# Second-layer experts of a two-layer vision tower: windows of 64 slots in place of windows of 128

## The chip, the cores and the metric

One core of a Trainium2 chip runs the whole program. The metric is the time on the device in microseconds (us). The engines are TensorE (PE; its weight loads are listed apart as PEld), VectorE (DVE), ScalarE (ACT), GpSimd (POOL) and SyncE (SP, which issues the transfers). The profile also gives the clock that TensorE was granted, as a share of 2.4 GHz.

## The reference, cut to what matters

Thirty-two images of 36 patches pass through a patch embedding, attention, a routed layer with 64 experts, a second attention, and the routed layer that is changed here. The tokens are 32 x 36 = 1152 vectors of 128 features.

```python
logits = xf @ gate_w.T                       # 8 experts
wts, idx = jax.lax.top_k(logits, 1)          # each token goes to one expert
wts = jax.nn.softmax(wts, axis=-1)
comb = jnp.einsum('nke,nk->ne', jax.nn.one_hot(idx, 8), wts)
h = jax.nn.silu(jnp.einsum('nd,eid->nei', xf, w1)) * jnp.einsum('nd,eid->nei', xf, w3)   # 512 inner
y = jnp.einsum('nei,edi->nd', h * comb[:, :, None], w2)
y = y + jax.nn.gelu(xf @ sw1.T, approximate=False) @ sw2.T     # shared expert
```

Only the chosen expert of a token matters, so the kernel sorts the tokens by expert and multiplies each stretch of the sorted row with the weights of its expert only. How many tokens each expert gets is known on the chip only.

## The kernel before, in words

Every engine runs its own program, written out by hand, and semaphores order them. The stages follow each other: patches and embedding, first attention, first router and sort, first experts with their spline tables, unsort, second attention, second router and sort, second experts, unsort, last norms, store.

The second sort is `route_and_sort(E1, 1, 1, ...)` on TensorE with `route(E1, 1, 1, INNER)` on VectorE. It counts the tokens of each of the 8 experts, gives each expert a start in a row of 1152 slots, and builds permutation matrices with which TensorE moves the tokens into sorted order. ScalarE copies the sorted tokens to `B[4]` (line 1225).

The second experts work in windows of 128 slots. Window k, for k = 0 to 7, is fixed: it begins where expert k begins and uses the weights of expert k. An expert with more than 128 tokens needs more windows, and since 1152 = 9 x 128, at most 8 (`NOV = NT - 1`) of these late windows can be needed. All 8 always run. For an unused one, its start is set to 1152, in the padding. `route` works out start and expert of each late window; the numbers end in `offs` and `ovx`. The engines load them into registers (`window_starts`, `late_weights`) and use them as addresses.

A window does this, all in f32:

- `up(k)` on PE (line 927): 4 pieces of w1 and 4 of w3, each a 128 x 128 weight that is loaded, then the window's slots as the moving operand. These are 8 matmuls with 8 different weights. For a late window the weights come from `ov1`, two buffers, filled by DVE (w1 and w3, line 1868) and ACT (w2, line 1249, `late_down`).
- `silu(k)` on ACT (line 1233) reads the four w1 products from PSUM.
- DVE multiplies them with the four w3 products into `gg` (line 1873).
- `down(k)` on PE (line 939): 4 matmuls with the four pieces of w2, summed in PSUM.
- `result(k)` on ACT (line 1242) copies the sum to `B[5]` at the window's start. What a window computes behind its own expert's tokens is overwritten by a later window.

TensorE's order is up(0), then up(k) and down(k-1) for k = 1 to 15, then down(15). While `up(k)` runs, ACT and DVE make `gg` of window k-1. `up(k)` waits for `g_done` of window k-2 and, for late windows, for `ov_up_ready`. TensorE loads four starts at k = 0, 4, 8, 12; ACT does so as well. DVE and ACT load all 8 late places at once, DVE ahead of the loop, ACT at the first late window.

Behind the loop TensorE transposes the results (line 601), makes the last three tiles of the shared expert (line 899), and unsorts (line 570). Line 661 is the helper `mm` of the second attention, which has matmuls of 64 and 65 moving columns with a 128 x 128 weight each.

Of the kernel before, what the change touches and what calls it, by code (L numbers as in the profile page):

```python
# [41 lines left out]
INNER = 512  # L42
NOV = NT - 1
GRP = 4
# [4 lines left out]
         ("slot", N), ("tile_end", 8), ("expert1", E0), ("invnorm", 1), ("sin_scale", 1), ("sin_bias", 1), ("kcol", 1), ("k128", 1),  # L49
# [16 lines left out]
def vit_kernel(nc, A, out, stop=99, dbg=None):  # L66
    with ExitStack() as ctx:
# [20 lines left out]
        W1 = E1 * INNER  # L88
        w1, w3, w2 = regW[:, 0:W1], regW[:, W1:2 * W1], regW[:, 2 * W1:3 * W1]
# [38 lines left out]
        ovx = sb("ovx", [128, NOV], I32)  # L128
# [36 lines left out]
        ov1 = regW[:, 13312:16384].rearrange("p (u w i) -> p u w i", u=2, w=3)  # L165
        sh_early = regA[:, 7808:7808 + 6 * 128]
# [184 lines left out]
        def _(pe):  # L351
# [157 lines left out]
            def route_and_sort(E, r, dup, meanwhile=lambda n: None):  # L509


                pe.wait_ge(S["oh_ready"], r + 1)
# [16 lines left out]
                for j in range(NT):  # L529
                    if j == 3:  # L530
                        pe.wait_ge(S["route_cols"], r + 1)
                        o = 512
                        late, late128, last_slot = small[0:E, 3:4], small[0:E, 4:5], small[0:E, 5:6]
                        nc.tensor.matmul(ps[0:NOV, o:o + E], late.to_broadcast([E, NOV]), C["triI"][0:E, 0:E], start=True, stop=True)
                        nc.tensor.matmul(ps[0:NOV, o + 64:o + 64 + E], late.to_broadcast([E, NOV]), tri, start=True, stop=True)
                        nc.tensor.matmul(ps[0:NOV, o + 128:o + 128 + E], last_slot.to_broadcast([E, NOV]), I[0:E, 0:E],
                                         start=True, stop=False)
                        post(nc.tensor.matmul(ps[0:NOV, o + 128:o + 128 + E], late128.to_broadcast([E, NOV]), tri,
                                              start=False, stop=True), "late_ps")
                    if j == 6:  # L540
                        pe.wait_ge(S["pair_cols"], r + 1)
                        for c in range(2):
                            last = nc.tensor.matmul(ps[0:1, 512 + c * 128:512 + c * 128 + NOV], small[0:NOV, 9 + c:10 + c],
                                                    I[0:NOV, 0:NOV], start=True, stop=True)
# [14 lines left out]
                    post(last, "perm_used")  # L559
# [389 lines left out]
            pe.wait_ge(S["y1_copied"], E1 + NOV)  # L949
# [9 lines left out]
        def _(act):  # L959
# [269 lines left out]
            def silu(k):  # L1229
# [3 lines left out]
                post(nc.scalar.activation(sg[:, k % 2, :], ps[:, (k % 2) * 1024:(k % 2) * 1024 + 512], ACT.Silu), "silu_done")  # L1233

            def result(k):

                if k % 4 == 0:
                    starts[:] = window_starts(act, k, 4)
# [13 lines left out]
            for k in range(1, E1 + NOV):  # L1252
# [4 lines left out]
            result(E1 + NOV - 1)  # L1257
# [68 lines left out]
        def _(dve):  # L1326
# [177 lines left out]
            def route(E, r, dup, weight):  # L1504
                M = dup * E
                dve.wait_ge(S["rank_ps"], r + 1)
# [11 lines left out]
                step(nc.vector.tensor_scalar(k64[0:E, 0, 0:8], C["tile_end"][0:E, :], small[0:E, 0:1], None, ALU.is_lt, ALU.add,  # L1518
                                             accum_out=small[0:E, 3:4]))
                step(nc.vector.tensor_scalar(small[0:E, 4:5], small[0:E, 3:4], 128.0, None, ALU.mult))  # L1520
                done(dve, nc.vector.tensor_scalar(small[0:E, 5:6], small[0:E, 2:3], -128.0, None, ALU.add), "route_cols")
# [3 lines left out]
                kc = C["kcol"][0:NOV, :]  # L1525
                o = 512
                in_k = k64[0:NOV, 0, 0:E]
                step(nc.vector.tensor_scalar(in_k, ps[0:NOV, o:o + E], kc, None, ALU.is_le))
                step(nc.vector.scalar_tensor_tensor(in_k, ps[0:NOV, o + 64:o + 64 + E], kc, in_k, ALU.is_le, ALU.subtract))
                step(nc.vector.scalar_tensor_tensor(k64[0:NOV, 1, 0:E], ps[0:NOV, o + 128:o + 128 + E], C["k128"][0:NOV, :], in_k,  # L1530
                                                    ALU.subtract, ALU.mult, accum_out=small[0:NOV, 11:12]))
                step(nc.vector.scalar_tensor_tensor(k64[0:NOV, 2, 0:E], C["expert1"][0:NOV, 0:E], 1.0, in_k, ALU.mult, ALU.mult,
                                                    accum_out=small[0:NOV, 12:13]))

                step(nc.vector.tensor_scalar(small[0:NOV, 8:9], small[0:NOV, 12:13], 0.0, float(N), ALU.is_equal, ALU.mult))
                step(nc.vector.tensor_tensor(small[0:NOV, 10:11], small[0:NOV, 11:12], small[0:NOV, 8:9], ALU.add))
                step(nc.vector.tensor_scalar(small[0:NOV, 8:9], small[0:NOV, 12:13], 1.0, 0.0, ALU.subtract, ALU.max))
                done(dve, nc.vector.tensor_scalar(small[0:NOV, 9:10], small[0:NOV, 8:9], float(weight), None, ALU.mult), "pair_cols")
# [3 lines left out]
                nc.vector.tensor_copy(offs[0:1, E:E + NOV], ps[0:1, 640:640 + NOV])  # L1542
                done(dve, nc.vector.tensor_copy(ovx[0:1, :], ps[0:1, 512:512 + NOV]), "pairs_ready")
# [318 lines left out]
            places = late_weights(dve, 0, NOV, (E1 - 1) * INNER)  # L1862
            for k in range(E1 + NOV):
                if E1 <= k + 1 < E1 + NOV:
# [8 lines left out]
                post(nc.vector.tensor_tensor(gg[:, k % 2, :], ps[:, (k % 2) * 1024 + 512:(k % 2) * 1024 + 1024], sg[:, k % 2, :],  # L1873
# [12 lines left out]
def pack(a):  # L1886
# [79 lines left out]
    c["k128"] = i * 128  # L1966
    c["one"] = i * 0 + 1
# [21 lines left out]
```

## Time and profile before

| | us |
|---|---|
| median of 3 runs | 657.07 (656.57 to 658.59) |
| the profiled execution | 658.49 |
| its span in the trace | 656.7 |
| windows of the second experts, start to last result | 584.9 to 629.3 |

The page gives for each engine the busy time and its share of the span, and the span in 40 slices of 16.4 us, among them a line with the granted clock in tenths. The slices from 36 on are the second experts and what follows.

| 584.9 to 630.5 us | busy us |
|---|---|
| PE | 44.60 of 45.60 |
| PEld | 44.23 |
| DVE | 19.29 |
| ACT | 18.95 |

A matmul in f32 stands as two records in the trace, so `up` has 16 records and `down` 8. A record's duration holds its way through the array. Matmuls overlap in that, so the pace is read from the distance between starts.

### The profile page before, as it was taken

What the parts mean: (1) busy time and instruction counts of PE and PEld (TensorE: products, weight loads), DVE (VectorE), ACT (ScalarE), POOL (GpSimd) and SP (SyncE); (2) the same over time, 40 slices, a digit from 0 to 9 for tenths busy, and PEclk for the clock granted to TensorE, in tenths of its full rate; (3) what the DMA queues carried; (4) which work ended last, traced back from release to release, by engine and by line L of the source; (5) the groups of instructions that cost most, each with busy time, mean ns of one, the idle gap of its engine ahead of it and who ended that gap; (6) DMA issues with size and microseconds to landing.
All of it is one profiled execution on the core that took longest, in us unless ns stands there. A gap on an engine that the chain in (4) does not pass through costs nothing.

```text
span 656.7 us, 10114 instructions
## 1 busy us (share of the span) xinstructions
PE 491.2 (75%) x3838; PEld 360.6 (55%) x3838; DVE 417.0 (63%) x1046; ACT 219.6 (33%) x406; POOL 54.7 (8%) x88
## 2 busy tenths in 40 slices
PE   4966355378578776988987877986934977989996
PEld 2543244336512275865543445664922967579996
DVE  0458665687679947464489996898496252523474
ACT  0127702235374324123435444334004012133530
POOL 0010011103000000132000000001020010010002
PEclk9989555579979979798999997997556577799999
DMA  8991000000020000000000000000000350000000
GB/s 313 439 295 40 0 0 1 0 1 1 1 97 1 0 1 1 1 1 1 2 1 1 2 1 1 1 2 0 1 0 0 145 200 41 1 1 2 1 1 37
DMA packets 5152, 26.94 MB, mean 41 GB/s; under 512 B 753, under 2 KB 3057, under 8 KB 4209
## 3 DMA queue, kind: packets, MB, share of 16 engines
q1 hardware_dynamic: 5104, 26.30, 11.1%
q8 instruction: 31, 0.51, 0.3%
q14 instruction: 17, 0.13, 0.1%
HBM read 25.70 MB, written 0.59 MB: 40 GB/s over the span
## 4 chain that ended last, share of the span: by engine, by line
PE 46%; DVE 36%; issue 9%; ACT 5%; POOL 2%; DMA 1%; DVEq 1%; ACTq 0%; POOLq 0%; SPq 0%
PE ps L570 6%; PE ps L661 6%; PE ps L927 4%; PE ps L360 4%; DVE lower L1717 4%; PE ps L677 4%; DVE k L1715 4%; PE ps L556 3%; DVE regA L1641 3%; PE ps L678 3%; DVE regA L1589 2%; PE ps L939 2%; PE ps L593 2%; PE ps L899 2%; POOL rstd L1273 1%
## 5 line engine op out<-in xcount | busy, mean ns | idle before, releaser
L1641 DVE SCALAR_TENSOR_TENSOR regA<-ps,regW 128x384 f32<-128x384 f32 x96 | 49.0, 552 | 19.1 <-ACT regW L1109 18.3
L677 PE MATMUL ps<-regW 128*128 128x384 f32 x96 | 44.3, 544 | 10.4 <-DVE regA L1641 7.5
L1109 ACT ACTIVATE regW<-ps 128x384 f32<-128x384 f32 x48 | 23.6, 492 | 82.1 <-PE ps L678 82.1
L1300 POOL TENSOR_TENSOR rstd<-rstd,mhalf 128x1 f32<-128x1 f32 x36 | 21.4, 593 | 314.2 <-DVE rstd L1562 314.2
L678 PE MATMUL ps<-regW 128*128 128x384 f32 x96 | 41.5, 516 | 0.0
L1623 DVE COPY_PREDICATED regA<-masks,ps 128x768 f32<-128x768 uint8 x45 | 40.5, 985 | 0.2 <-DVE ball L1610 0.2
L593 PE MATMUL ps<-ball,regW 128*128 x256 | 33.2, 293 | 9.0 <-DVE ball L1627 6.1
L593 PEld LDWEIGHTS ps<-ball,regW 128*128 128x128 f32 x256 | 32.1, 205 | 10.3 <-issue 10.2
L624 PE MATMUL ps<-ohs,regA 128*128 128x384 bf16 x96 | 25.1, 344 | 15.3 <-ACT ball L1080 9.8
L1067 ACT ACTIVATE ball<-ps 128x128 f32 x80 | 22.2, 278 | 38.2 <-PE ps L593 19.7
L360 PE MATMUL ps<-regA,tokw 128*128 128x432 f32 (+1 forms) x72 | 26.7, 533 | 9.5 <-DMA regA<-in_patches 9.5
L556 PE MATMUL ps<-ball 128*128 128x384 bf16 x162 | 29.8, 341 | 4.7 <-DVE ball L1497 4.7
L927 PE MATMUL ps<-ball,regW 128*128 x256 | 31.1, 275 | 1.8 <-ACT ball L1225 1.8
L1717 DVE TENSOR_TENSOR lower<-lower,k 128x30 f32<-128x30 f32 (+14 forms) x90 | 29.9, 332 | 3.1
L1589 DVE COPY regA<-ps 128x128 f32 x64 | 18.7, 292 | 20.2 <-PE ps L593 11.4
L1715 DVE TENSOR_TENSOR k<-lower 128x30 f32<-128x30 f32 (+14 forms) x90 | 30.3, 336 | 1.9
L1873 DVE TENSOR_TENSOR regA<-ps,regA 128x512 f32<-128x512 f32 x16 | 11.1, 692 | 31.9 <-ACT regA L1233 31.9
L927 PEld LDWEIGHTS ps<-ball,regW 128*128 128x128 f32 x256 | 29.8, 192 | 2.2 <-issue 2.2
L677 PEld LDWEIGHTS ps<-regW 128*128 128x128 f32 x96 | 15.6, 198 | 21.7 <-DVE regA L1641 13.7
L678 PEld LDWEIGHTS ps<-regW 128*128 128x128 f32 x96 | 19.3, 201 | 13.9 <-issue 2.1
L694 PEld LDWEIGHTS ps<-regA 128*32 128x32 f32 x1152 | 18.5, 115 | 15.3 <-issue 10.9
L360 PEld LDWEIGHTS ps<-regA,tokw 128*128 128x128 f32 x72 | 14.6, 205 | 20.5 <-issue 18.7
(293 smaller groups left out, 1021.1 us busy)
## 6 DMA issues: line engine op xcount, KB each, us to landing
regW<-in_w SPq DMA_DIRECT2D x3, 2048.0 KB, 7.5
regW<-in_wd SPq DMA_DIRECT2D x1, 4096.0 KB, 20.2
regW<-in_wu SPq DMA_DIRECT2D x1, 4096.0 KB, 26.9
regA<-in_patches SPq DMA_DIRECT2D x2, 1296.0 KB, 10.6
regA<-in_tab SPq DMA_DIRECT2D x2, 1024.0 KB, 14.4
regW<-in_qkw SPq DMA_DIRECT2D x1, 1544.0 KB, 6.8
regA<-in_patches SPq DMA_DIRECT2D x1, 972.0 KB, 15.1
cst<-in_consts SPq DMA_DIRECT2D x1, 941.5 KB, 9.7
```

The costliest lines, as they stand in the source:

```text
L360: last = nc.tensor.matmul(ps[:, (2 * g + far) * 512:(2 * g + far) * 512 + w], tokw[:, k * 256 + far * 128:k * 256 + far * 128 + 128], patc ...
L556: last = nc.tensor.matmul(ps[:, 1536 + g * 512:1536 + g * 512 + 384], part[:, j * 128:(j + 1) * 128], perms[j % 2][:, g * 384:(g + 1) * 38 ...
L570: last = nc.tensor.matmul(ps[:, o:o + 128], unperm[s_][:, i * 128:(i + 1) * 128], yrows[:, s_, :], start=(s_ == 0), stop=(s_ == NT - 1))
L593: last = nc.tensor.matmul(ps[:, o:o + 128], wt, B[4][:, bass.ds(at[i], 128)], start=True, stop=True)
L661: return nc.tensor.matmul(ps[:, o:o + n], lhsT, rhs, start=True, stop=True)
L677: nc.tensor.matmul(unit_at(n, 0, 384), w[:, HD + 1:TURNS], x, start=True, stop=True)
L678: post(nc.tensor.matmul(unit_at(n, 1, 384), w[:, 0:2 * HD], x, start=True, stop=True), "unit_ps")
L927: last = nc.tensor.matmul(ps[:, o:o + 128], wt, B[4][:, bass.ds(starts[k % 4], 128)], start=True, stop=True)
L1623: post(nc.vector.copy_predicated(dst, m[:, c * 384:(c + 1) * 384].unsqueeze(1).to_broadcast([128, 2, 384]), src), "tab_used")
L1641: ins = nc.vector.scalar_tensor_tensor(featT[:, r % 6, low, :, 0 if side else 33:32 if side else 65], unit_at(n, 1, 384).rearrange("p (c t ...
L1715: own(nc.vector.tensor_tensor(t, lower3[:, j + 1:32, j:j + 1].to_broadcast([128, n, j]), lower3[:, j:j + 1, 0:j].to_broadcast([128, n, j]) ...
L1717: own(nc.vector.tensor_tensor(rows_, rows_, t, ALU.add))
```

## The change

The second layer's windows have 64 slots (`W1 = 64`). There are 8 fixed ones, and `NOV1 = 1152 / 64 - 1 = 17` late ones, so 25 in all (`WINDOWS`). `up` has the same 8 matmuls for each window and `down` the same 4, each with 64 moving columns in place of 128. `silu` and the multiplication have 256 columns in place of 512, `result` has 64 in place of 128. The late weights are copied as before, 512 columns at a time, for 17 windows in place of 8. Registers for late places are loaded four at a time by DVE and ACT, at windows 8, 12, 16, 20 and 24; starts are loaded at 0, 4, ... 24. The second route compares with 17 half ends in place of 8 ends, and works on 17 rows; two constants are added (`half_end`, 17 columns, and `k64`, 1 column). The first layer's windows stay at 128 slots and `NOV` = 8 late ones.

```diff
+W1, NOV1 = 64, N // 64 - 1
...
+        WINDOWS = E1 + NOV1
...
             def up(k):
                 if k % 4 == 0:
-                    starts[:] = window_starts(pe, k, 4)
+                    starts[:] = window_starts(pe, k, min(4, WINDOWS - k))
...
-                        o = (k % 2) * 1024 + v * 512 + c * 128
+                        o = (k % 2) * 1024 + v * 512 + c * W1
                         wt = w[:, k * INNER + c * 128:k * INNER + (c + 1) * 128] if k < E1 else ov1[:, k % 2, v, c * 128:(c + 1) * 128]
-                        last = nc.tensor.matmul(ps[:, o:o + 128], wt, B[4][:, bass.ds(starts[k % 4], 128)], start=True, stop=True)
+                        last = nc.tensor.matmul(ps[:, o:o + W1], wt, B[4][:, bass.ds(starts[k % 4], W1)], start=True, stop=True)
...
-                    last = nc.tensor.matmul(ps[:, 2048 + (k % 2) * 512:2176 + (k % 2) * 512], wt, gg[:, k % 2, c * 128:(c + 1) * 128],
+                    last = nc.tensor.matmul(ps[:, 2048 + (k % 2) * 512:2048 + (k % 2) * 512 + W1], wt, gg[:, k % 2, c * W1:(c + 1) * W1],
...
-            for k in range(1, E1 + NOV):
+            for k in range(1, WINDOWS):
                 up(k)
                 down(k - 1)
-            down(E1 + NOV - 1)
+            down(WINDOWS - 1)
...
-                post(nc.scalar.activation(sg[:, k % 2, :], ps[:, (k % 2) * 1024:(k % 2) * 1024 + 512], ACT.Silu), "silu_done")
+                post(nc.scalar.activation(sg[:, k % 2, 0:4 * W1], ps[:, (k % 2) * 1024:(k % 2) * 1024 + 4 * W1], ACT.Silu), "silu_done")
...
-                post(nc.scalar.activation(B[5][:, bass.ds(starts[k % 4], 128)], ps[:, 2048 + (k % 2) * 512:2176 + (k % 2) * 512],
+                post(nc.scalar.activation(B[5][:, bass.ds(starts[k % 4], W1)], ps[:, 2048 + (k % 2) * 512:2048 + (k % 2) * 512 + W1],
...
-                if k == E1:
-                    places[:] = late_weights(act, 0, NOV, (E1 - 1) * INNER)
-                post(nc.scalar.activation(ov1[:, k % 2, 2, :], w2[:, bass.ds(places[k - E1], INNER)], ACT.Copy), "ov_down_ready")
+                if k % 4 == 0:
+                    places[:] = late_weights(act, k - E1, min(4, WINDOWS - k), (E1 - 1) * INNER)
+                post(nc.scalar.activation(ov1[:, k % 2, 2, :], w2[:, bass.ds(places[k % 4], INNER)], ACT.Copy), "ov_down_ready")
...
             def route(E, r, dup, weight):
                 M = dup * E
+                width, late_n = (128, NOV) if r == 0 else (W1, NOV1)
+                ends = C["tile_end" if r == 0 else "half_end"]
...
-                step(nc.vector.tensor_scalar(k64[0:E, 0, 0:8], C["tile_end"][0:E, :], small[0:E, 0:1], None, ALU.is_lt, ALU.add,
+                step(nc.vector.tensor_scalar(k64[0:E, 0, 0:late_n], ends[0:E, :], small[0:E, 0:1], None, ALU.is_lt, ALU.add,
                                              accum_out=small[0:E, 3:4]))
...
-            places = late_weights(dve, 0, NOV, (E1 - 1) * INNER)
-            for k in range(E1 + NOV):
-                if E1 <= k + 1 < E1 + NOV:
-
+            for k in range(WINDOWS):
+                if E1 <= k + 1 < WINDOWS:
+
+                    if (k + 1) % 4 == 0:
+                        places = late_weights(dve, k + 1 - E1, min(4, WINDOWS - k - 1), (E1 - 1) * INNER)
                     dve.wait_ge(S["up_ps"], k)
                     for v, w in enumerate((w1, w3)):
-                        last = nc.vector.tensor_copy(ov1[:, (k + 1) % 2, v, :], w[:, bass.ds(places[k + 1 - E1], INNER)])
+                        last = nc.vector.tensor_copy(ov1[:, (k + 1) % 2, v, :], w[:, bass.ds(places[(k + 1) % 4], INNER)])
...
-                post(nc.vector.tensor_tensor(gg[:, k % 2, :], ps[:, (k % 2) * 1024 + 512:(k % 2) * 1024 + 1024], sg[:, k % 2, :],
+                post(nc.vector.tensor_tensor(gg[:, k % 2, 0:4 * W1], ps[:, (k % 2) * 1024 + 512:(k % 2) * 1024 + 512 + 4 * W1], sg[:, k % 2, 0:4 * W1],
                                              ALU.mult), "g_done")
```

## Rows read from the trace of the kernel before

**Rows 1.** The page: span, PE's busy line, the granted clock in 40 slices.

```profile
span 656.7 us, 10114 instructions
...
PE 491.2 (75%) x3838; PEld 360.6 (55%) x3838; DVE 417.0 (63%) x1046; ACT 219.6 (33%) x406; POOL 54.7 (8%) x88
...
PEclk9989555579979979798999997997556577799999
```

**Rows 2.** Windows by stage: stretch, its us, busy us per engine (records), clock, DMA.

```profile
540.00:584.90 44.90, 36.40 (x246) 26.78 (x246) 18.86 (x59) 8.44 (x11) 3.73 (x5) 0.77 0.08 32
584.90:630.50 45.60, 44.60 (x395) 44.23 (x396) 19.29 (x37) 18.95 (x41) 0.18 (x1) 1.00 0.01 2
630.50:656.70 26.20, 20.77 (x187) 20.58 (x185) 15.76 (x54) 2.62 (x3) 5.21 (x9) 0.99 0.06 23
```

**Rows 3.** Chain that ended last, in order of time: start, us, what, records.

```profile
584.30 0.61 issue
584.92 3.83 PE ps L927 x32
588.75 0.89 PE ps L939 x8
589.64 1.79 PE ps L927 x16
...
626.31 0.61 ACT regA L1233
...
626.94 0.70 DVE regA L1873
...
627.68 1.17 PE ps L939 x8
```

**Rows 4.** By line at full clock: duration min/median/max (ns), first and last start.

```profile
L661 PE MATMUL ps<-ohs,regW x16: 275/275/294, 448.9 to 450.6; 128*128 128x64 f32 x16
...
L927 PE MATMUL ps<-ball,regW x16: 275/275/275, 594.8 to 596.5; 128*128 x16
```

**Rows 5.** Groups of ACT and DVE in the expert stage: busy, mean ns, idle before.

```profile
L1873 DVE TENSOR_TENSOR regA<-ps,regA 128x512 f32<-128x512 f32 x16 | 11.1, 692 | 31.9 <-ACT regA L1233 31.9
L1233 ACT ACTIVATE regA<-ps 128x512 f32<-128x512 f32 x16 | 9.6, 597 | 17.5 <-PE ps L927 17.4
L1868 DVE COPY regW<-regW 128x512 f32 x16 | 6.0, 418 | 0.0
L1249 ACT ACTIVATE regW<-regW 128x512 f32 x8 | 5.0, 623 | 0.7 <-issue 0.7
L1242 ACT ACTIVATE ball<-ps 128x128 f32 x16 | 4.4, 278 | 7.2 <-PE ps L939 7.2
```

**Rows 6.** Timelines: a narrow DVE operation, the first late copy, one route step.

```profile
448.48 0.28 DVE L1748 TENSOR_TENSOR HB<-ps,HA 128x128 f32<-128x128 f32 x1
...
606.84 0.63 ACT L1249 ACTIVATE regW<-regW 128x512 f32 x1 [0.70 <-issue]
...
569.37 0.20 DVE L1518 TENSOR_SCALAR_CACHE_REDUCE k<-cst,small 8x8 f32<-8x8 f32 x1
```

**Rows 7.** 64-column matmuls of the second attention: timeline row, row by line.

```profile
448.90 1.97 PE L661 MATMUL ps<-ohs,regW 128*128 128x64 f32 x16 [1.47 <-DVE HB L1748]
...
L661 PE MATMUL ps<-tokw,regW x16: 421/421/421, 511.3 to 514.5; 128*128 128x64 f32 x16
```

**Rows 8.** Windows: stretches at either clock, columns as in rows 2.

```profile
447.80:451.00 3.20, 2.10 (x19) 2.13 (x20) 3.06 (x8) 0.13 (x1) 1.43 (x2) 1.00 0.00 0
451.20:458.40 7.20, 2.75 (x14) 2.56 (x12) 6.75 (x19) 3.36 (x4) 1.01 (x2) 0.50 0.00 0
...
509.20:529.50 20.30, 20.30 (x93) 19.69 (x92) 6.12 (x21) 0.49 (x1) 0.00 (x0) 0.50 0.51 205
541.50:550.00 8.50, 8.50 (x40) 8.50 (x41) 2.76 (x11) 0.00 (x0) 1.79 (x4) 0.50 0.22 94
550.20:552.60 2.40, 2.31 (x21) 2.12 (x19) 0.00 (x0) 0.05 (x1) 0.00 (x0) 1.00 0.00 0
...
583.20:584.90 1.70, 0.00 (x0) 0.00 (x0) 0.00 (x0) 1.68 (x2) 1.62 (x1) 1.00 0.00 0
```

More of the change, by code:

```diff
@@ L48 @@
 CONST = [("ident", 128), ("maskimg", PI), ("maskU", 32), ("maskT", 32), ("triS", 128), ("triI", 128),
-         ("slot", N), ("tile_end", 8), ("expert1", E0), ("invnorm", 1), ("sin_scale", 1), ("sin_bias", 1), ("kcol", 1), ("k128", 1),
+         ("slot", N), ("tile_end", 8), ("half_end", NOV1), ("expert1", E0), ("invnorm", 1), ("sin_scale", 1), ("sin_bias", 1), ("kcol", 1), ("k128", 1), ("k64", 1),
          ("slotcol", NT), ("keybias", E0), ("prefer", E1), ("one", 1), ("from_cell", GRID)]
@@ L87, in vit_kernel @@
         wd, wu = regW[:, 0:E0 * 128], regW[:, E0 * 128:]
-        W1 = E1 * INNER
-        w1, w3, w2 = regW[:, 0:W1], regW[:, W1:2 * W1], regW[:, 2 * W1:3 * W1]
+        WF = E1 * INNER
+        w1, w3, w2 = regW[:, 0:WF], regW[:, WF:2 * WF], regW[:, 2 * WF:3 * WF]
         gate = sb("gate", [128, E1])
@@ L127, in vit_kernel @@
         offs = sb("offs", [128, E0 + NOV], I32)
-        ovx = sb("ovx", [128, NOV], I32)
+        ovx = sb("ovx", [128, NOV1], I32)
         hb = sb("hb", [128, 2, 128])
@@ L509, in route_and_sort @@
             def route_and_sort(E, r, dup, meanwhile=lambda n: None):
+                late_n = NOV if r == 0 else NOV1
                 pe.wait_ge(S["oh_ready"], r + 1)
@@ L533, in route_and_sort @@
                         late, late128, last_slot = small[0:E, 3:4], small[0:E, 4:5], small[0:E, 5:6]
-                        nc.tensor.matmul(ps[0:NOV, o:o + E], late.to_broadcast([E, NOV]), C["triI"][0:E, 0:E], start=True, stop=True)
-                        nc.tensor.matmul(ps[0:NOV, o + 64:o + 64 + E], late.to_broadcast([E, NOV]), tri, start=True, stop=True)
-                        nc.tensor.matmul(ps[0:NOV, o + 128:o + 128 + E], last_slot.to_broadcast([E, NOV]), I[0:E, 0:E],
+                        nc.tensor.matmul(ps[0:late_n, o:o + E], late.to_broadcast([E, late_n]), C["triI"][0:E, 0:E], start=True, stop=True)
+                        nc.tensor.matmul(ps[0:late_n, o + 64:o + 64 + E], late.to_broadcast([E, late_n]), tri, start=True, stop=True)
+                        nc.tensor.matmul(ps[0:late_n, o + 128:o + 128 + E], last_slot.to_broadcast([E, late_n]), I[0:E, 0:E],
                                          start=True, stop=False)
-                        post(nc.tensor.matmul(ps[0:NOV, o + 128:o + 128 + E], late128.to_broadcast([E, NOV]), tri,
+                        post(nc.tensor.matmul(ps[0:late_n, o + 128:o + 128 + E], late128.to_broadcast([E, late_n]), tri,
                                               start=False, stop=True), "late_ps")
@@ L542, in route_and_sort @@
                         for c in range(2):
-                            last = nc.tensor.matmul(ps[0:1, 512 + c * 128:512 + c * 128 + NOV], small[0:NOV, 9 + c:10 + c],
-                                                    I[0:NOV, 0:NOV], start=True, stop=True)
+                            last = nc.tensor.matmul(ps[0:1, 512 + c * 128:512 + c * 128 + late_n], small[0:late_n, 9 + c:10 + c],
+                                                    I[0:late_n, 0:late_n], start=True, stop=True)
                         post(last, "pairs_ps")
@@ L944, in _ @@
             up(0)
-            for k in range(1, E1 + NOV):
+            for k in range(1, WINDOWS):
                 up(k)
                 down(k - 1)
-            down(E1 + NOV - 1)
-            pe.wait_ge(S["y1_copied"], E1 + NOV)
+            down(WINDOWS - 1)
+            pe.wait_ge(S["y1_copied"], WINDOWS)
             columns_to_rows(1)
@@ L1232, in silu @@
                     act.wait_ge(S["g_done"], k - 1)
-                post(nc.scalar.activation(sg[:, k % 2, :], ps[:, (k % 2) * 1024:(k % 2) * 1024 + 512], ACT.Silu), "silu_done")
+                post(nc.scalar.activation(sg[:, k % 2, 0:4 * W1], ps[:, (k % 2) * 1024:(k % 2) * 1024 + 4 * W1], ACT.Silu), "silu_done")
             def result(k):
                 if k % 4 == 0:
-                    starts[:] = window_starts(act, k, 4)
+                    starts[:] = window_starts(act, k, min(4, WINDOWS - k))
                 act.wait_ge(S["y1_ps"], k + 1)
@@ L1241, in result @@
                     act.wait_ge(S["y1_copied"], k)
-                post(nc.scalar.activation(B[5][:, bass.ds(starts[k % 4], 128)], ps[:, 2048 + (k % 2) * 512:2176 + (k % 2) * 512],
+                post(nc.scalar.activation(B[5][:, bass.ds(starts[k % 4], W1)], ps[:, 2048 + (k % 2) * 512:2048 + (k % 2) * 512 + W1],
                                           ACT.Copy), "y1_copied")
             def late_down(k):
-                if k == E1:
-                    places[:] = late_weights(act, 0, NOV, (E1 - 1) * INNER)
-                post(nc.scalar.activation(ov1[:, k % 2, 2, :], w2[:, bass.ds(places[k - E1], INNER)], ACT.Copy), "ov_down_ready")
+                if k % 4 == 0:
+                    places[:] = late_weights(act, k - E1, min(4, WINDOWS - k), (E1 - 1) * INNER)
+                post(nc.scalar.activation(ov1[:, k % 2, 2, :], w2[:, bass.ds(places[k % 4], INNER)], ACT.Copy), "ov_down_ready")
             silu(0)
-            for k in range(1, E1 + NOV):
+            for k in range(1, WINDOWS):
                 silu(k)
                 result(k - 1)
-                if E1 <= k + 1 < E1 + NOV:
+                if E1 <= k + 1 < WINDOWS:
                     late_down(k + 1)
-            result(E1 + NOV - 1)
+            result(WINDOWS - 1)
             rows_out(1)
@@ L1516, in route @@
                 perm_to(r, 0, 3)
-                step(nc.vector.tensor_scalar(k64[0:E, 0, 0:8], C["tile_end"][0:E, :], small[0:E, 0:1], None, ALU.is_lt, ALU.add,
+                step(nc.vector.tensor_scalar(k64[0:E, 0, 0:late_n], ends[0:E, :], small[0:E, 0:1], None, ALU.is_lt, ALU.add,
                                              accum_out=small[0:E, 3:4]))
-                step(nc.vector.tensor_scalar(small[0:E, 4:5], small[0:E, 3:4], 128.0, None, ALU.mult))
-                done(dve, nc.vector.tensor_scalar(small[0:E, 5:6], small[0:E, 2:3], -128.0, None, ALU.add), "route_cols")
+                step(nc.vector.tensor_scalar(small[0:E, 4:5], small[0:E, 3:4], float(width), None, ALU.mult))
@@ L1522, in route @@
+                done(dve, nc.vector.tensor_scalar(small[0:E, 5:6], small[0:E, 2:3], -float(width), None, ALU.add), "route_cols")
                 perm_to(r, 3, 5)
                 dve.wait_ge(S["late_ps"], r + 1)
-                kc = C["kcol"][0:NOV, :]
+                kc = C["kcol"][0:late_n, :]
                 o = 512
-                in_k = k64[0:NOV, 0, 0:E]
-                step(nc.vector.tensor_scalar(in_k, ps[0:NOV, o:o + E], kc, None, ALU.is_le))
-                step(nc.vector.scalar_tensor_tensor(in_k, ps[0:NOV, o + 64:o + 64 + E], kc, in_k, ALU.is_le, ALU.subtract))
@@ L1530, in route @@
[L1530 to L1535, printed above, removed]
@@ L1536, in route @@
-                step(nc.vector.tensor_tensor(small[0:NOV, 10:11], small[0:NOV, 11:12], small[0:NOV, 8:9], ALU.add))
-                step(nc.vector.tensor_scalar(small[0:NOV, 8:9], small[0:NOV, 12:13], 1.0, 0.0, ALU.subtract, ALU.max))
-                done(dve, nc.vector.tensor_scalar(small[0:NOV, 9:10], small[0:NOV, 8:9], float(weight), None, ALU.mult), "pair_cols")
+                in_k = k64[0:late_n, 0, 0:E]
+                step(nc.vector.tensor_scalar(in_k, ps[0:late_n, o:o + E], kc, None, ALU.is_le))
@@ new lines, in route @@
+                step(nc.vector.scalar_tensor_tensor(in_k, ps[0:late_n, o + 64:o + 64 + E], kc, in_k, ALU.is_le, ALU.subtract))
+                step(nc.vector.scalar_tensor_tensor(k64[0:late_n, 1, 0:E], ps[0:late_n, o + 128:o + 128 + E], C["k128" if r == 0 else "k64"][0:late_n, :], in_k,
+                                                    ALU.subtract, ALU.mult, accum_out=small[0:late_n, 11:12]))
+                step(nc.vector.scalar_tensor_tensor(k64[0:late_n, 2, 0:E], C["expert1"][0:late_n, 0:E], 1.0, in_k, ALU.mult, ALU.mult,
+                                                    accum_out=small[0:late_n, 12:13]))
@@ new lines, in route @@
+                step(nc.vector.tensor_scalar(small[0:late_n, 8:9], small[0:late_n, 12:13], 0.0, float(N), ALU.is_equal, ALU.mult))
+                step(nc.vector.tensor_tensor(small[0:late_n, 10:11], small[0:late_n, 11:12], small[0:late_n, 8:9], ALU.add))
+                step(nc.vector.tensor_scalar(small[0:late_n, 8:9], small[0:late_n, 12:13], 1.0, 0.0, ALU.subtract, ALU.max))
+                done(dve, nc.vector.tensor_scalar(small[0:late_n, 9:10], small[0:late_n, 8:9], float(weight), None, ALU.mult), "pair_cols")
@@ L1541, in route @@
                 nc.vector.tensor_copy(offs[0:1, 0:E], srow[0:1, 0:E])
-                nc.vector.tensor_copy(offs[0:1, E:E + NOV], ps[0:1, 640:640 + NOV])
-                done(dve, nc.vector.tensor_copy(ovx[0:1, :], ps[0:1, 512:512 + NOV]), "pairs_ready")
+                nc.vector.tensor_copy(offs[0:1, E:E + late_n], ps[0:1, 640:640 + late_n])
+                done(dve, nc.vector.tensor_copy(ovx[0:1, 0:late_n], ps[0:1, 512:512 + late_n]), "pairs_ready")
                 if r == 0:
@@ L1861, in _ @@
             dve.wait_ge(S["in_ffn2"], 48)
[L1862 to L1864 removed]
+            for k in range(WINDOWS):
+                if E1 <= k + 1 < WINDOWS:
+                    if (k + 1) % 4 == 0:
+                        places = late_weights(dve, k + 1 - E1, min(4, WINDOWS - k - 1), (E1 - 1) * INNER)
                     dve.wait_ge(S["up_ps"], k)
                     for v, w in enumerate((w1, w3)):
[L1868 removed]
+                        last = nc.vector.tensor_copy(ov1[:, (k + 1) % 2, v, :], w[:, bass.ds(places[(k + 1) % 4], INNER)])
                     post(last, "ov_up_ready")
@@ L1966, in pack @@
     c["k128"] = i * 128
+    c["half_end"] = np.broadcast_to(np.arange(1, NOV1 + 1) * W1, (128, NOV1))
+    c["k64"] = i * W1
     c["one"] = i * 0 + 1
```

## The prediction

> **What bounds the kernel now.** I read the page first: TensorE is busy 75% of the span, and its clock is full in the last quarter [rows 1]. That is an average, so I then cut the span by stage. The stage of the second experts takes 45.6 us; TensorE is busy 44.6 of them, its weight loads 44.2, DVE and ACT 19 each, at a granted clock of 1.00 [rows 2]. The chain of waits says the same: after 0.61 us in which only registers are loaded it is nothing but `up` (16 records, 1.79 us) and `down` (8 records, 0.89 us) in turn. A window costs 2.68 us, with no step of ACT or DVE between them until the last window [rows 3]. So TensorE alone sets this stage. The question for each window is what bounds TensorE inside it: the moving columns, which the change halves, or the 128 x 128 weight that is loaded for every matmul, which it leaves.
>
> **The price of a record.** With 128 moving columns 16 records of L927 start from 594.8 to 596.5, so 1.7 / 15 = 0.113 us apart. With 64 moving columns, the same f32, a fresh 128 x 128 weight for each matmul and the same clock, 16 records of L661 start from 448.9 to 450.6: again 0.113 us apart [rows 4]. The chain gives the finer figure, 1.79 / 16 = 0.112 us [rows 3]. Halving the columns buys nothing; the load sets the pace. PEld is busy as long as PE in both stretches [rows 2, 8]. I take 0.112 us for a record of the changed kernel. The lower end would be a pace that follows the columns, 0.056 us, for which no row speaks.
>
> The Trainium skill, TensorE: Matmul & The Clock Gate, section LDWEIGHTS, speaks against the change: a weight load takes time by its own columns, here 128, whatever streams afterwards. The row agrees in kind, since the pace stays 0.113 us at 64 columns. The page's section on the back-to-back issue gap has instead about 60 cycles for a matmul of 1 to 64 columns, without loads. An estimate by that is 2 x 60 / 2.4 GHz = 50 ns a record and a stage shorter by some 13 us; that is the rival of the other sign below.
>
> **Part by part, at full clock.**
> 1. Windows. Before: 16 x 2.68 = 42.9 us. After: 25 x 2.68 = 67.0 us. It is all on the path: +24.1 us. The slots multiplied fall from 2048 to 1600, but the records rise from 384 to 600, and it is records that cost.
> 2. The last window's tail. Here ACT and DVE do stand on the path: 0.61 and 0.70 us, then `down` [rows 3]. ACT takes 597 ns for 512 columns and 278 for 128 [rows 5], so 0.83 ns a column; with 256 columns 0.38 us, -0.21. DVE takes 692 ns for 512 [rows 5] and 280 for 128 [rows 6], so 1.07 ns a column; with 256 columns 0.42 us, -0.27. The last copy of 64 columns saves 0.05. Together -0.5 us. In all other windows these steps are hidden behind 1.79 us of the next `up`.
> 3. Late copies. 17 windows in place of 8, still 512 columns each: two of 418 ns on DVE and one of 623 ns on ACT [rows 5]. A late window then holds 0.84 + 0.42 = 1.26 us of DVE and 0.62 + 0.38 + 0.23 = 1.23 us of ACT. Both lie below 2.68 us: nothing. They would show only if the pace of TensorE fell below 1.3 us a window.
> 4. Registers. ACT's first late copy had 0.70 us of waiting for its registers in front of it [rows 6]; now five such groups stand on ACT, five on DVE, and TensorE loads starts seven times in place of four. Queued behind ACT's load is `silu` of the next window, and behind that `gg` and `down`. ACT's window with both kinds of load is 1.23 + 0.70 + about 0.70 = 2.6 us, just under 2.68. For TensorE the loads at windows 4, 8 and 12 cost nothing in the chain, which is an even beat behind the first 0.61 us [rows 3]. I take nothing. The upper bound is three more on TensorE at 0.61 and four more on DVE or ACT at 0.70, all uncovered: +4.6 us. Below nothing there is no reason.
> 5. Route. The step on 17 in place of 8 half ends took 0.20 us with 8 [rows 6], and the casts and small matmuls widen likewise; they run beside the sort, which is matmuls of 384 columns on TensorE. Nothing; at most 0.2 us. The 18 constant columns are loaded with the rest ahead of everything; 0 to 0.1 us.
> 6. What follows (transposes, shared expert, unsort, norms) is as before, 26.2 us [rows 2].
>
> Sum: +24.1 - 0.5 = +23.6 us. On the profiled execution, 658.5 = 656.7 of span and 1.8 around it, that gives 682.1. This execution is 1.4 over the median of the runs, so on the median of 657.1 I have **680.7 us**. With the register loads, the route and 0.5% of run-to-run spread this case reaches from 678 to 687.
>
> **Rivals.**
>
> *The clock falls inside the stage.* Only the clock can turn this into something larger. At 448.90, after 1.47 us of idle, a stretch of 64-column matmuls began at full clock and ran without a gap [rows 7]. About 2.2 us later the clock had gone to 0.50 [rows 8], though TensorE had not rested in between. From 509.2 to 529.5 it was busy throughout, with such narrow matmuls nearly all of the time, and stayed at 0.50 [rows 8]. There 16 records start 511.3 to 514.5, 0.213 us apart [rows 7]. Wide ones differ: 8.5 us of 128-column matmuls from 541.5 on were followed by full clock [rows 8]. The changed stage starts like the stretch at 448.9: 1.7 us of idle from 583.2 on [rows 8], full clock before it, then narrow matmuls. If it falls there, nothing in the stage brings it back. Then about 1.6 us of the stage run full (half way between falling at once and about 3 us in), which is 14 records; the other 586 take 0.213 us: 124.8 us. Against 42.9 that is +83.5. Behind the stage the first wide matmuls still run at 1.2 GHz. The stretch from 541.5 lost half of 8.5 us in this way; I take 3.5 us (2 to 5). Sum +83.5 + 3.5 - 0.5 = +86.5, or 743.6 us, 737 to 750. For it: the stretch at 448.9 is the nearest row there is. Against it: that stretch ended in a stage with long rests, and in the expert stage TensorE rests at the start only; with 128 columns the same 1.7 us of idle did not cost the clock [rows 3, 8]. The idle just before the narrow matmuls is what they have in common, and whether it weighs enough depends on where it falls against whatever sets the clock, which the rows don't give. The section on depth-cycling of the same page of the Trainium skill says that short rests between groups of matmuls can make the clock swing; by that this would be the case.
>
> *The pace follows the columns* (the other side). If a record cost under 42.9 / 600 = 0.072 us, the kernel would be faster. At half of 0.112, 0.056 us (DVE with 1.26 us a window still fits), a window would take 24 x 0.056 = 1.34 us, the stage 33.6, and the whole 657.1 - 9.3 - 0.5 = 647 us. The place is PEld: its loads would have to run faster than the 0.113 us at which they pace both shapes [rows 4]. Nothing speaks for it except that L661 reads fixed addresses and L927 reads a register.
>
> *Feeding breaks* (the change doesn't keep TensorE fed). If each register group on DVE or ACT stopped TensorE and the clock fell only late or for a part of the stage, times lie between 687 and 737. The even beat of the windows before, late ones included, speaks against it.
>
> **How the numbers follow.** Full clock throughout: 0.56. Clock falls at the start: 0.36. Between the two: 0.05. Pace by columns: 0.03. The forecast is the likeliest, 680.7 us, its own range 678 to 687. The range for 8 in 10 has to take in both large cases, since the first alone leaves 0.44 out: 677 to 750. Faster or slower by 0.3% is about what a measurement of this kernel can tell from no change. Only the pace by columns is faster, 0.03; to land within 0.3% the pace would have to be near 0.072 us by chance, 0.01; slower 0.96.
>
> **What would show it.** In the changed kernel's chain, `up` should again be 16 records in 1.79 us and `down` 8 in 0.89, 25 times, with no ACT or DVE piece until the end; the stage's row should show 600 records and a clock of 1.00; the last window's ACT and DVE pieces should be near 0.38 and 0.42 us. If a window takes 5.1 us at a clock of 0.50, the clock rival holds. If `up` takes under 1.2 us, my reading that the load sets the pace is wrong. Pieces of ACT, DVE or issue at windows 8, 12, 16, 20 and 24 would mean that registers cost what I put at nothing.

## The result, and the profile after

| | before | changed |
|---|---|---|
| median of the runs, us | 657.15 (656.57 to 658.59, 4 runs) | 741.96 (741.09 to 742.32, 4 runs) |
| span of the profiled execution | 656.7 | 740.3 |
| ratio | 1 | 1.1285 (1.1264 to 1.1306) |

The change costs 84.8 us, not the 23.6 that I forecast. The time lies in the stated range, at the place of the first rival (743.6 us), which I had held for less likely than the other case.

The page of the changed kernel, which answers to [rows 1]. In the slices of the experts' stage the granted clock is 5 where it was 9.

```profile
span 740.3 us, 10704 instructions
...
PE 575.2 (78%) x4054; PEld 444.5 (60%) x4054; DVE 423.1 (57%) x1073; ACT 225.8 (31%) x433; POOL 54.5 (7%) x88
...
PEclk9997555698897979999998897555577855555569
```

TensorE has 216 records more, as the sum said (600 - 384), and is busy for 84 us more. The chain of waits of the changed kernel, in order of time (it answers to [rows 3]):

```profile
583.67 1.14 ACT ball L1228
584.80 0.58 issue
585.39 4.59 PE ps L930 x32
589.98 1.71 PE ps L942 x8
591.69 3.41 PE ps L930 x16
595.10 1.71 PE ps L942 x8
...
704.33 3.41 PE ps L930 x16
707.74 3.43 PE ps L942 x16
...
711.56 2.18 PE ps L604 x9
```

A window takes 3.41 + 1.71 = 5.12 us in an even beat, where it took 2.68. There is no piece of ACT, DVE or register loading between the first window and the last. So TensorE was fed all the time, and the late copies and registers cost nothing on the path. What changed is the price of a record, 0.213 us. The stretches of the same stage, windows view, columns as in [rows 2]:

```profile
567.80:583.60 15.80, 15.80 (x110) 9.82 (x108) 7.68 (x24) 1.30 (x2) 0.00 (x0) 1.00 0.00 0
583.70:585.30 1.60, 0.00 (x0) 0.00 (x0) 0.00 (x0) 1.58 (x2) 1.52 (x1) 1.00 0.00 0
585.40:588.10 2.70, 2.70 (x24) 2.70 (x25) 0.17 (x1) 1.08 (x2) 0.17 (x1) 1.00 0.02 6
588.20:711.50 123.30, 122.95 (x577) 122.76 (x576) 25.08 (x64) 24.16 (x66) 0.00 (x0) 0.50 0.00 1
711.60:714.40 2.80, 2.80 (x14) 2.80 (x15) 2.80 (x5) 0.62 (x1) 0.00 (x0) 0.50 0.02 6
714.50:737.90 23.40, 20.41 (x183) 20.21 (x182) 12.85 (x49) 1.90 (x3) 5.20 (x9) 1.00 0.00 1
```

Read downwards: full clock and full work in the sort; 1.6 us without a single record; 2.7 us of narrow matmuls at full clock, without a gap; then half clock for 123 us in which TensorE is busy for 122.95. The clock comes back 2.9 us after the transposes (line 604) have begun, when the 128-column matmuls of the shared expert run.

The account: from the first `up` to the end of the last `down` it is 711.16 - 585.39 = 125.8 us, where before it was 628.85 - 584.92 = 43.9, so +81.8. What follows takes 29.1 us in place of 27.8, +1.3, since it begins at half clock. The stage began 0.5 us later. Together 83.6, the difference of the spans. The route isn't the reason for the later start: a kernel below with the same route began its stage at 584.75.

The groups of the stage show what the smaller terms measured (to [rows 5]):

```profile
L1874 DVE COPY regW<-regW 128x512 f32 x34 | 12.8, 420 | 0.4
L1879 DVE TENSOR_TENSOR regA<-ps,regA 128x256 f32<-128x256 f32 x25 | 10.6, 425 | 106.0 <-ACT regA L1236 106.0
L1252 ACT ACTIVATE regW<-regW 128x512 f32 x17 | 10.6, 623 | 1.4 <-issue 1.4
L1236 ACT ACTIVATE regA<-ps 128x256 f32<-128x256 f32 x25 | 9.6, 384 | 64.1 <-PE ps L930 64.1
L1245 ACT ACTIVATE ball<-ps 128x64 f32 x25 | 5.6, 223 | 35.4 <-PE ps L942 35.4
```

`silu` at 256 columns takes 384 ns and the multiplication 425, near the 0.38 and 0.42 us that I had worked out. ACT's five register groups idle it for 1.4 us in all, off the path.

### The profile page after: what moved, and what is told of

Read it like the earlier page. It is cut to its first block, busy times and chain, and to the rows that moved or that the text cites. A ratio compares the mean times of both kernels' runs of the same rounds, so it can differ in the third digit from the quotient of the medians.

```text
span 740.3 us, 10704 instructions
## 1 busy us (share of the span) xinstructions
PE 575.2 (78%) x4054; PEld 444.5 (60%) x4054; DVE 423.1 (57%) x1073; ACT 225.8 (31%) x433; POOL 54.5 (7%) x88
## 4 chain that ended last, share of the span: by engine, by line
PE 52%; DVE 32%; issue 7%; ACT 4%; POOL 2%; DMA 1%; DVEq 1%; ACTq 0%; POOLq 0%; SPq 0%
PE ps L930 11%; PE ps L942 6%; PE ps L573 5%; PE ps L664 5%; PE ps L362 4%; DVE lower L1722 3%; PE ps L680 3%; DVE k L1720 3%; PE ps L559 3%; DVE regA L1646 3%; PE ps L681 3%; DVE regA L1594 2%; DVE regA L1628 2%; PE ps L596 2%; PE ps L902 2%
## 5 line engine op out<-in xcount | busy, mean ns | idle before, releaser
L930 PE MATMUL ps<-ball,regW 128*128 x400 | 87.9, 412 | 1.8 <-ACT ball L1228 1.8
L930 PEld LDWEIGHTS ps<-ball,regW 128*128 128x128 f32 x400 | 85.7, 324 | 2.1 <-issue 2.1
L1879 DVE TENSOR_TENSOR regA<-ps,regA 128x256 f32<-128x256 f32 x25 | 10.6, 425 | 106.0 <-ACT regA L1236 106.0
L1112 ACT ACTIVATE regW<-ps 128x384 f32<-128x384 f32 x48 | 23.6, 491 | 82.0 <-PE ps L681 82.0
L942 PE MATMUL ps<-regA,regW 128*128 128x64 f32 x200 | 47.7, 421 | 0.0
L942 PEld LDWEIGHTS ps<-regA,regW 128*128 128x128 f32 x200 | 45.5, 333 | 0.0
L596 PE MATMUL ps<-ball,regW 128*128 x256 | 33.2, 293 | 9.1 <-DVE ball L1632 6.1
L596 PEld LDWEIGHTS ps<-ball,regW 128*128 128x128 f32 x256 | 32.0, 206 | 10.4 <-issue 10.2
L1594 DVE COPY regA<-ps 128x128 f32 x64 | 18.6, 291 | 20.2 <-PE ps L596 11.4
L1236 ACT ACTIVATE regA<-ps 128x256 f32<-128x256 f32 x25 | 9.6, 384 | 64.1 <-PE ps L930 64.1
L680 PEld LDWEIGHTS ps<-regW 128*128 128x128 f32 x96 | 15.6, 199 | 21.6 <-DVE regA L1646 13.6
```

What stands on the lines that cost most here:

```text
L680: nc.tensor.matmul(unit_at(n, 0, 384), w[:, HD + 1:TURNS], x, start=True, stop=True)
L930: last = nc.tensor.matmul(ps[:, o:o + W1], wt, B[4][:, bass.ds(starts[k % 4], W1)], start=True, stop=True)
L942: last = nc.tensor.matmul(ps[:, 2048 + (k % 2) * 512:2048 + (k % 2) * 512 + W1], wt, gg[:, k % 2, c * W1:(c + 1) * W1], start=(c == 0), st ...
```

## The experiments

Theory A: the clock falls because idle time and narrow matmuls come together at the wrong place, and then narrow matmuls, however dense, don't bring it back. Theory B: narrow matmuls alone lose the clock. Theory C: the 17 late windows starve TensorE. Every kernel was run beside the kernel before, whose median was 656.2 to 657.4 us each time.

An experiment that moves the stage in time could change the clock by that alone. The clock rose for the last time ahead of the stage at 567.67 us in the changed kernel (567.50 to 567.65 is at 0.50, 567.70 to 567.85 at 1.00), 17.7 us before `up(0)`. In the kernel before, the two filled versions of the changed kernel (11 and 5 matmuls), the 25 wide windows and the 16 narrow ones without filling, this distance is 17.7 to 17.8 us as well. So these compare at the same timing.

**Filling the idle time.** In TensorE's program of the changed kernel, ahead of the waits for the experts' weights and the sorted tokens:

```diff
+            pe.wait_ge(S["s1_used"], 12)
+            for _ in range(11):
+                nc.tensor.matmul(ps[:, 3072:3072 + 384], oneb[:], perms[0][:, 0:384], start=True, stop=True)
             pe.wait_ge(S["in_ffn2"], 48)
             pe.wait_ge(S["sorted_ready"], 2)
```

The added wait makes sure that the spare PSUM bank is free; the first of the matmuls starts without a gap behind the sort.

> The changed kernel, with 11 matmuls of 384 bf16 columns (to a spare PSUM bank, result unused) in the 1.8 us in which TensorE waits for the sorted tokens ahead of up(0). Theory A (the clock falls because that idle and the narrow matmuls behind it come together): clock 1.00 through the stage, a window 2.68 us, 657 + 24.1 - 0.5 = 681 us. Theory B (narrow matmuls alone lose the clock, whatever stands ahead): the clock falls in the stage all the same, 5.12 us a window, about 742 to 744 us.

Measured: 681.88 us (681.75 to 682.14), ratio 1.0373 (1.0356 to 1.0391). The chain of this kernel, and its stage in the windows view:

```profile
582.97 1.79 PE ps L916 x11
584.76 3.75 PE ps L933 x32
588.51 0.89 PE ps L945 x8
589.40 1.79 PE ps L933 x16
```

```profile
584.80:651.50 66.70, 66.66 (x596) 66.52 (x596) 22.94 (x60) 25.04 (x67) 0.13 (x1) 1.00 0.01 1
```

Eleven matmuls whose result nobody reads save 60 us. The same 600 records in the same order now run at full clock to the end, 66.7 us. Theory B falls: dense narrow matmuls keep the clock once they have it. What stands ahead of them decides whether they lose it. This is also the case that the prediction took for the likeliest: 680.7 against 681.9.

**Twenty-five windows, 128 columns moved.** The changed kernel, with the matmuls, `silu` and the multiplication as wide as before:

```diff
-                        o = (k % 2) * 1024 + v * 512 + c * W1
+                        o = (k % 2) * 1024 + v * 512 + c * 128
...
-                        last = nc.tensor.matmul(ps[:, o:o + W1], wt, B[4][:, bass.ds(starts[k % 4], W1)], start=True, stop=True)
+                        last = nc.tensor.matmul(ps[:, o:o + 128], wt, B[4][:, bass.ds(starts[k % 4], 128)], start=True, stop=True)
```

and likewise in `down`, line 1236 and line 1879; `result` still copies 64.

> The changed kernel's 25 windows of 64 slots, but every matmul of up and down moves 128 columns, and silu and the multiplication work on 512 as before; only the 64 wanted columns are copied out. Theory A and B alike: the clock stays at 1.00 as in the kernel before, records keep 0.112 us, and the whole cost is the number of records: 657.1 + 9 x 2.68 = 681.2 us, though twice as many columns are multiplied as in the changed kernel. Theory C (late copies and register loads can't feed 17 late windows): gaps in front of up in the late windows, over 690 us.

Measured: 683.23 us (682.40 to 683.46), ratio 1.0394 (1.0376 to 1.0411). Chain and stage of this kernel:

```profile
584.16 0.58 issue
584.75 3.83 PE ps L930 x32
588.58 0.89 PE ps L942 x8
589.48 1.79 PE ps L930 x16
```

```profile
583.00:584.70 1.70, 0.00 (x0) 0.00 (x0) 0.00 (x0) 1.66 (x2) 1.56 (x1) 1.00 0.00 0
584.80:651.50 66.70, 66.32 (x592) 66.12 (x592) 28.57 (x60) 30.33 (x67) 0.14 (x1) 1.00 0.01 1
```

The idle time is back, 1.7 us, and the clock stays. Moving 64 columns of waste with each matmul is 58.7 us faster than leaving them out. The nine windows more cost 683.2 - 657.4 = 25.8 us, close to 9 x 2.68 = 24.1; in the traces the stage takes 68.06 us against 43.93, so 24.1. The 17 late windows with full-size ACT and DVE work left no gap: theory C falls.

**Sixteen windows, 64 columns.** The kernel before, with `up`, `silu`, the multiplication, `down` and `result` cut to the first 64 slots of each window:

```diff
...
-                        last = nc.tensor.matmul(ps[:, o:o + 128], wt, B[4][:, bass.ds(starts[k % 4], 128)], start=True, stop=True)
+                        last = nc.tensor.matmul(ps[:, o:o + 64], wt, B[4][:, bass.ds(starts[k % 4], 64)], start=True, stop=True)
...
```

It leaves out the slots 64 to 127 of each window, so it does half the work.

> The kernel before with 16 windows of which only the first 64 of 128 slots are multiplied, activated and copied (the other slots of each window are left out). Same number of records, half the columns. Theories A and B: the clock falls about 2.8 us into the stage, as in the changed kernel, and 384 records cost 0.213 us but for the first 24: 657.1 + 360 x 0.101 = +36.5, + about 1 behind the stage, - 0.5: 694 us, slower with half the work. If the fall had to do with the 17 late windows: clock 1.00, 656.6 us.

Measured: 695.10 us (694.43 to 696.59), ratio 1.0576 (1.0554 to 1.0598).

```profile
583.90:586.50 2.60, 2.60 (x24) 2.60 (x24) 0.21 (x1) 1.03 (x2) 0.13 (x1) 1.00 0.02 6
586.60:664.50 77.90, 77.50 (x365) 77.31 (x364) 15.29 (x37) 13.58 (x39) 0.00 (x0) 0.50 0.00 1
```

The windows are those of the kernel before, only narrower, and the clock falls 2.7 us into the stage as in the changed kernel. So the width is what exposes the stage, not the number of windows nor the 17 late ones. Half the work takes 38 us longer.

**The same, with the idle time filled.** The two edits above together.

> As the 16 narrow windows (the other 64 slots of each window left out), with the 11 filling matmuls in the idle time ahead of up(0). Theory A: the clock stays, and since the weight loads set the pace a record costs 0.112 us with 64 columns as with 128: 657.4 - 0.5 = 656.9 us, no gain from half the columns. If the pace follows the columns at full clock after all, 384 records of 0.056 to 0.08 us: 636 to 645 us. Theory B: 694 us.

Measured: 656.06 us (655.21 to 658.05), ratio 0.9983 (0.9969 to 0.9997).

```profile
582.50:624.00 41.50, 41.50 (x372) 41.33 (x371) 11.71 (x31) 14.05 (x38) 0.37 (x1) 1.00 0.01 2
```

41.50 us hold 372 records, 0.112 us each: the pace of 128 columns. At full clock half the columns buy nothing but the shorter steps of ACT and DVE in the last window. That settles the price of a record in the stage itself, and with it the prediction's rival of a pace by columns. The clock stayed at 1.00 here too, but the last rise came 18.6 us before `up(0)` and not 17.7, so this is not as clean a pair with the unfilled kernel as the filling above.

**Moving the idle time.** Three kernels, each the changed one with wide matmuls ahead of the last step of the second sort (12, 16 and 18 of them), so that idle time and stage come 1.9, 2.6 and 2.9 us later. The edit with 16:

```diff
...
                     n = r * NT + j
                     pe.wait_ge(S["perm_made"], n + 1)
+                    if j == NT - 1 and r == 1:
+                        pe.wait_ge(S["s1_used"], 12)
+                        for _ in range(16):
+                            nc.tensor.matmul(ps[:, 3072:3072 + 384], oneb[:], perms[0][:, 0:384], start=True, stop=True)
```

> The changed kernel with 16 matmuls of 384 bf16 columns (spare bank, unused) ahead of the last step of the second sort, so that the 1.8 us of idle and the stage behind it come 2.6 us later; the idle itself stays. Theory A with the point that it matters where the idle falls against the clock's own decisions (which came 588.15, 567.67, 557.43 us in the changed kernel, and in the kernel before at the same distance from the same work): the clock stays, 681 + 2.6 = 683.6 us in every run. Without that point, and by theory B: the clock falls, 742 + 2.6 = 744.6 us.

> The changed kernel with 12 wide matmuls ahead of the last sort step, so that the idle time and the stage come 1.9 us later than in the changed kernel. Whether the clock stays depends, by theory A, on where the idle time falls against the clock's decisions: 684 us if most of the idle lies in the part of the time that also holds the wide matmuls, 744 us if the narrow ones share it. With the decisions at the same distance from the last rise as in the changed kernel it is near the limit; I expect the fall, 744. Theory B: 744 always.

> The changed kernel with 18 wide matmuls ahead of the last sort step, idle and stage 2.9 us later. [...] Theory B, or if the place of the idle does not matter: the fall, 745 us.

For 2.9 us I had expected the clock to stay, 684 us.

| idle and stage later by | runs, us | clock in the stage of the profiled execution | last rise of the clock before `up(0)` |
|---|---|---|---|
| 0 (the changed kernel) | 741.96 (741.09 to 742.32, 4 runs) | 0.50 | 17.7 us |
| 1.9 us | 680.85, 682.39, 745.15 | 1.00 | 20.6 us |
| 2.6 us | 743.16 (742.86 to 743.59, 4 runs) | 0.50 | 21.2 us |
| 2.9 us | 685.96 (685.42 to 686.90, 3 runs) | 1.00 | 20.7 us |

The chain of the one with 2.6 us, then that of the one with 2.9 us:

```profile
583.63 1.46 PE ps L563 x9
585.09 1.76 issue
586.85 4.64 PE ps L934 x32
591.49 1.71 PE ps L946 x8
```

```profile
583.53 1.46 PE ps L563 x9
584.99 1.76 issue
586.75 3.78 PE ps L934 x32
590.53 0.89 PE ps L946 x8
```

Both have the same 1.76 us of waiting and the same narrow matmuls behind it; ahead of it one has 16 added matmuls and the other 18. They end 57 us apart. So the length of the idle time and what stands next to it don't decide by themselves. Nor does the amount of wide work ahead: with 12 added matmuls (in two runs of three) and with 18 the clock stayed, with 16 it fell. What is left, and does not contradict the last column, is when the idle time and the stage come relative to the clock's last rise; no run changed that alone, so it is argued and not shown.

Two of my three forecasts missed. With 2.6 us I had expected the clock to stay. There the last rise stood 579.02 - 565.66 = 13.4 us ahead of line 507 (the matmuls on positions ahead of the last step of the sort), where the changed kernel had 580.16 - 567.67 = 12.5, and I had taken the same distance for this kernel. With 1.9 us I had expected the fall, and two runs of three kept the clock. The third took 64 us longer, at a granted clock of 0.755 over the whole run in place of 0.832, which is what the kernels whose stage fell have (0.756 to 0.764). No trace shows where in that run the clock fell. With 2.9 us the clock stayed as expected, 686.0 against 684; behind the stage it was at 0.50 once more for a short while. I can't place the moment of the fall well enough to forecast such a case.

**Half the filling.** As the first experiment, with 5 matmuls in place of 11.

> The changed kernel with 5 of the 11 filling matmuls, 0.8 us of work at the front of the idle time, so that about 0.95 us of idle stays right ahead of up(0). [...] If only the whole length of the idle matters and half of it is harmless: 682 us.

I had expected that the clock falls as before, 742 us. Measured: 740.73 us (740.31 to 741.62), ratio 1.1284 (1.1262 to 1.1307). The chain:

```profile
582.26 0.81 PE ps L916 x5
583.07 0.95 issue
584.02 4.64 PE ps L933 x32
588.66 1.71 PE ps L945 x8
```

0.95 us of idle in place of 1.8 saves nothing. What was left of it stood right ahead of the narrow matmuls. Whether that place or the length left counts was not separated, since no run left the idle time at the front and filled its end.

**The lesson turned round.** The second attention of the kernel before has narrow matmuls at half clock, among them the 20.3 us at 0.50 in [rows 8]. They are widened for the clock alone:

```diff
...
-                    last = mm(E_BANK[b] * 512 + h * 64, inverse_T[:, (b - GROUPS[g][0]) * NH + h, :], rhs_v[b % 6][:, h, :], 64)
+                    wide = 2 if h < NH - 1 else 1
+                    last = mm(E_BANK[b] * 512 + h * 64, inverse_T[:, (b - GROUPS[g][0]) * NH + h, :], rhs_v[b % 6][:, h:h + wide, :], 64 * wide)
...
-                              delta[PLACE[b]][:, h, :], 65)
+                              delta[PLACE[b]][:, h:h + (2 if h % 4 < 3 else 1), :], 65 * (2 if h % 4 < 3 else 1))
```

> The kernel before, with the narrow matmuls of the second attention widened for nothing but the clock: each of the matmuls per head (64 or 65 moving columns) also moves the next head's columns, 128 or 130, except where the next head's would leave the PSUM bank; the extra columns are overwritten by the next matmul, so the result is the same. By what the stage of the experts showed: at 1.2 GHz a record costs 0.213 us with 64 columns as with 128, so widening is free, and wide matmuls are followed by full clock. The stretch from 507.8 to 529.9 us, 96 records bound by TensorE, should rise after about 5 us and lose half of what remains: about -8 us, 649 us. If the rest of the engines set this stretch, or the clock stays at 0.50 all the same: 657.4 us, no change.

Measured: 645.12 us (640.59 to 645.83, 6 runs), ratio 0.9801 (0.9772 to 0.9830). The chain over that stretch, first of the kernel before, then of this one, and the first part of it in the windows view:

```profile
507.84 10.50 PE ps L661 x48
518.34 1.39 PE ps L807 x2
519.73 10.13 PE ps L661 x48
529.86 1.39 PE ps L807 x2
```

```profile
503.54 8.32 PE ps L661 x48
511.86 0.70 PE ps L808 x2
512.56 5.30 PE ps L661 x48
517.86 0.70 PE ps L808 x2
```

```profile
503.54:509.20 5.66, 5.66 (x26) 5.66 (x27) 0.76 (x2) 0.46 (x1) 0.00 (x0) 0.50 0.01 4
509.40:517.80 8.40, 8.40 (x74) 8.13 (x73) 5.30 (x19) 0.49 (x1) 0.00 (x0) 1.00 0.58 215
```

5.7 us of wide matmuls at 0.50 are followed by full clock, where the narrow ones stayed at 0.50 for 20.3 us. At 0.50 widening was free: 26 records in 5.66 us, 0.218 each, as the narrow ones of [rows 8] had (93 in 20.30 us). The stretch takes 518.56 - 503.54 = 15.0 us in place of 531.25 - 507.84 = 23.4, so 8.4 us less, where I had counted 8. The whole gains 12 us: this kernel was already 4.3 us ahead when the stretch began (503.54 against 507.84), from the widened matmuls in front of it. It does the same computation and is faster than both kernels.

## Why the prediction was wrong, point by point

The step that failed is the clock in the price of a record. The forecast put it at 1.00 throughout, so 600 records at 0.112 us and +24.1 us; that case had 0.56, and the rival of a falling clock 0.36. In the changed kernel the clock stayed at 1.00 for the first 2.8 us of the stage only, and the 577 records of the row behind it took 0.213 us each: +81.8 us.

The rival had the mechanism, the place and the price: a fall near the start of the stage (I had taken 1.6 us in, it was 2.8), 0.213 us for a record, and nothing in the stage that brings the clock back. Its sum was 743.6 us against 742.0 measured. It came out a little high because I had taken the fall too early and the loss behind the stage too large (below).

What I held against it was weak. That the wide windows survived the same idle time said little about narrow ones: of the experiments the one with 25 wide windows kept the clock behind the same 1.7 us, and the one with 16 narrow windows lost it. That the stage has no later rests didn't matter: one rest at its start was enough. The row that spoke for the rival, the stretch at 448.9 with the same 1.5 us of idle and the same narrow matmuls [rows 7, 8], was the only one of its shape that I had, and there the clock had fallen. I should have gone by it. The sentence on rests between groups of matmuls (the Trainium skill, TensorE: Matmul & The Clock Gate, section on depth-cycling) pointed the same way. In this trace a single rest of 1.7 us stood ahead of the fall, and with the same rest the outcome could still go either way (the moved kernels above).

- The price of a record: right at full clock, 0.112 us for 64 and for 128 columns (the filled 16 windows), and in the rival right at half, 0.213. That the weight load is what sets it is argued from the equal price at both widths and from PEld, which is busy as long as PE; no run changed the loads.
- Windows, +24.1 us at full clock: right. With the idle time filled the stage has 600 records, and the whole is 24.5 us over the kernel before beside it (681.88 - 657.4), against my +23.6.
- The last window's tail, -0.5 us: right in size (384 and 425 ns), but it only counts at full clock. With the idle time filled, 651.08 - 650.15 = 0.93 us lie between the last `up` and the last `down`, where the kernel before had 627.68 - 626.29 = 1.39. At half clock `down` of the window before still ran, and the chain has no ACT or DVE piece there but the last copy.
- Late copies, registers and route at nothing: right. The chain is even from the first window to the last, and the loads idle ACT for 1.4 us off the path.
- Behind the stage, +3.5 us in the rival (2 to 5): mis-sized, it was 1.3. I had sized it by a stretch that spent 8.5 us at 0.50. Here the clock came back 2.9 us after the transposes began, and half of that is 1.4.
- The page [rows 1]: I read its clock as full in the last quarter. It is 9 in the last five slices only, the five before are 6, 5, 7, 7 and 7. Nothing hangs on it, as the stage's own row has 1.00.
- The other two rivals: a pace by columns is excluded by the filled 16 windows; starved windows are excluded by the 25 wide ones.

That the fall took idle time and narrow matmuls together is shown by taking away either, at the same timing. The two are needed but not enough, as the moved kernels show. What decides then stays open.

## What to carry to other kernels

Where every matmul brings its own 128 x 128 weight in f32, count weight loads, not columns: here windows under 128 slots multiplied the loads and saved nothing. Even with the clock kept, 25 windows took 681.9 and 683.2 us, where 16 took 657. And before narrowing matmuls, ask whether the new stream would still win the clock back if it lost it; a stage can be fully busy and stay at half clock for 123 us. Where narrow matmuls are unavoidable, move more columns than are needed up to the width that the load hides, or fill a short wait ahead of them, all of it, with wide matmuls that nobody reads.

## What the runs showed of the hardware that I had not expected

- Unused matmuls in 1.8 us of idle time save 60 us (742.0 to 681.9), and 0.8 us of them save nothing (740.7).
- The outcome is steady from run to run in most kernels (the four runs of the changed one lie within 1.2 us) and split in one (680.85, 682.39, 745.15). The clock's last rise stood 17.7 to 17.8 us ahead of `up(0)` in the profiled executions of six kernels, among them the kernel before (584.92 - 567.17) and the changed one (585.39 - 567.67), though everything lay 0.5 us later in the second.
- Widening the 64- and 65-column matmuls of the second attention, much of which ran at half clock, made the whole kernel 2% faster (645.12 us).
